# A macaron block on eight cores: tanh in place of SiLU in the second feed-forward pass, another order of loads, new orders on every engine, and no constant products on TensorE

### Which function is being tuned?

```python
def fp4_quant_dequant(x):
    xb = x.reshape(shape[:-1] + (shape[-1] // 16, 16))
    scale = jnp.maximum(jnp.max(jnp.abs(xb), axis=-1, keepdims=True) / 6.0, 1e-12)
    idx = jnp.searchsorted(_MID, jnp.abs(xb / scale))
    return (_GRID[idx] * jnp.sign(xb / scale) * scale).reshape(shape)

def fp4_linear(x, w):
    return jnp.einsum('bsk,nk->bsn', fp4_quant_dequant(x), fp4_quant_dequant(w))

def ffn(x):                                   # 128 -> 352 -> 128
    h = silu(fp4_linear(x, w_gate)) * fp4_linear(x, w_up)
    return fp4_linear(h, w_down)

def attention(x):                             # 16 heads of 8, 4 groups of keys, causal
    q, k, v = split(x @ w_qkv)
    q, k = rope(l2norm(q)), rope(l2norm(k))   # eps 1e-10
    return softmax(q @ k.T / sqrt(8) + causal) @ v @ w_o

x = x + 0.5 * ffn(layernorm(x))
x = x + attention(layernorm(x))
x = x + 0.5 * ffn(layernorm(x))
```

### What was edited?

- In the second pass ScalarE computes tanh(g/2) and VectorE (tanh(g/2) + 1) * g, which is twice SiLU; the first pass doubles in its product with up, and the down weights are scaled by 0.25 instead of 0.5. ScalarE loads tables twice instead of three times, the second time earlier.
- The first tile of x is issued on the queue of the gate weights, right behind their body; the last row of the gate weights moves to ScalarE's queue, and the last row of up behind up's body.
- The mean of w_o and its subtraction go from VectorE to ScalarE; the copies of v and half of the high parts of q and k go from ScalarE to VectorE; other evacuations swap engines.
- All 23 constant products go. The lists of all engines have another order, and the PSUM banks are assigned anew.

```diff
-        s_hdiv = Signal("h_divided", "G" * 10)
+        s_hdiv = Signal("h_divided", "GGGGVGGGGG")
...
-        s_hdeq = Signal("h_quantised", "GGGVGGVGGG")
+        s_hdeq = Signal("h_quantised", "GGGGGGGGGV")
...
-        s_wost = Signal("wo_statistics", "V")
-        s_womean = Signal("wo_mean", "V")
-        s_wocent = Signal("wo_centred", "V")
+        s_womean = Signal("wo_mean", "A")
+        s_wocent = Signal("wo_centred", "A")
...
-        s_x0Te = Signal("x0_evacuated", "AAAA")
+        s_x0Te = Signal("x0_evacuated", "VAAA")
...
-        s_silu = Signal("silu_ready", "A" * 10)
+        s_silu = Signal("silu_ready", "AAAAVVVVVV")
+        s_th = Signal("tanh_ready", "----AAAAAA")
...
-        s_hTe = Signal("h_evacuated", "AVAAAAAAAV")
+        s_hTe = Signal("h_evacuated", "AAAAAAAAVA")
...
-        s_x1T = Signal("x1_ready", "AAAV")
-        s_xout = Signal("out_ready", "AVVA")
+        s_x1T = Signal("x1_ready", "AAAA")
+        s_xout = Signal("out_ready", "AVVV")
...
-        s_v = Signal("v_ready", "AAAA")
+        s_v = Signal("v_ready", "VVVV")
...
-        s_rot = Signal("rotated", "VGGG")
+        s_rot = Signal("rotated", "VGVG")
...
-        s_khi = Signal("k_high", "AAAA")
-        s_qhi = Signal("q_high", "AAAA")
-        s_klo = Signal("k_low", "VGGV")
-        s_qlo = Signal("q_low", "VVVG")
+        s_khi = Signal("k_high", "AAVV")
+        s_qhi = Signal("q_high", "AAVV")
+        s_klo = Signal("k_low", "VVVG")
+        s_qlo = Signal("q_low", "VVVV")
...
-        s_kTe = Signal("kT_evacuated", "VVVV")
-        s_qTe = Signal("qT_evacuated", "AAVV")
+        s_kTe = Signal("kT_evacuated", "AAAV")
+        s_qTe = Signal("qT_evacuated", "AVVV")
...
-        s_pve = Signal("pv_evacuated", "VVVV")
+        s_pve = Signal("pv_evacuated", "VVVA")
...
-        s_oTe = Signal("oT_evacuated", "VVVA")
+        s_oTe = Signal("oT_evacuated", "VVVV")
...
-                   lambda p: hq[:, start_of(p, FP):start_of(p, FP) + PIECES[p][2]], smallest=SCALE_MIN)
...
             sp.dma_start(wraw[0:WP - 1, 0:FP], w_gate[0:whole, :].rearrange("(p c) k -> p (c k)", c=FC)).then_inc(l_gate, 16)
-            sp.dma_start(last_rows(wraw, 0), last_row(w_gate)).then_inc(l_gate, 16)
+            sp.dma_start(x[:, 0:D], x_in[0:P, :]).then_inc(l_x0, 16)
             sp.dma_start(xd[:, 1:NT, :], xv[:, 1:NT, :]).then_inc(l_xrest, 16)
...
-            identity(); attention_constants(); divide_blocks(qw, 0); root_x(0); back_x(0); divide_blocks(qw, 1)
-            dequantise(qw, 0); dequantise(qx, 0); divide_blocks(qw, 2); root_x(1); dequantise(qw, 1); back_x(1)
-            dequantise(qx, 1); root_x(2); back_x(2); dequantise(qx, 2); root_x(3); back_x(3); dequantise(qw, 2)
-            divide_blocks(qh, 0); dequantise(qx, 3); divide_blocks(qh, 1); dequantise(qh, 0); dequantise(qh, 1)
-            divide_blocks(qh, 2); divide_blocks(qh, 3); rope_sin(0); rope_cos(0); dequantise(qh, 2); root_a(0)
-            root_a(1); rope_sin(1); rope_cos(1); rotate(1); rope_sin(2); root_a(2); low_k(1); rope_cos(2); rotate(2)
-            root_a(3); low_k(2); rope_cos(3); hide_later(2); hide_later(3); rope_sin(3); rotate(3); hide_later(4)
-            hide_later(5); low_q(3); root_x(4); hide_later(6); back_x(4); dequantise(qx, 4); hide_later(7)
-            root_x(5); root_x(6); back_x(5); back_x(6); dequantise(qx, 5); dequantise(qx, 6); divide_blocks(qh, 4)
-            root_x(7); divide_blocks(qh, 5); back_x(7); dequantise(qx, 7); divide_blocks(qh, 6); dequantise(qh, 4)
-            dequantise(qh, 5); divide_blocks(qh, 7); divide_blocks(qh, 8); divide_blocks(qh, 9); dequantise(qh, 7)
-            dequantise(qh, 8); dequantise(qh, 9)
+            identity(); attention_constants(); divide_blocks(qw, 0); root_x(0); divide_blocks(qw, 1); back_x(0)
+            dequantise(qx, 0); dequantise(qw, 0); root_x(1); dequantise(qw, 1); root_x(2); back_x(1); back_x(2)
+            root_x(3); dequantise(qx, 1); dequantise(qx, 2); divide_blocks(qw, 2); back_x(3); dequantise(qx, 3)
+            divide_blocks(qh, 0); dequantise(qw, 2); dequantise(qh, 0); divide_blocks(qh, 1); divide_blocks(qh, 2)
+            divide_blocks(qh, 3); dequantise(qh, 1); rope_sin(0); rope_cos(0); dequantise(qh, 2); root_a(0)
+            dequantise(qh, 3); rope_sin(1); root_a(1); rope_cos(1); rotate(1); root_a(2); rope_cos(2); rope_sin(2)
+            root_a(3); rope_cos(3); hide_later(2); hide_later(3); rope_sin(3); rotate(3); hide_later(4); low_k(3)
+            hide_later(5); root_x(4); back_x(4); dequantise(qx, 4); root_x(5); back_x(5); dequantise(qx, 5)
+            hide_later(6); hide_later(7); root_x(6); back_x(6); dequantise(qx, 6); dequantise(qh, 4); root_x(7)
+            back_x(7); divide_blocks(qh, 5); dequantise(qx, 7); divide_blocks(qh, 6); dequantise(qh, 5)
+            divide_blocks(qh, 7); dequantise(qh, 6); divide_blocks(qh, 8); divide_blocks(qh, 9); dequantise(qh, 7)
+            dequantise(qh, 8)
         @block.scalar
         def _(act):
             def load_weights():
                 whole = FC * (WP - 1)
-                act.dma_start(last_rows(wraw, 1), last_row(w_up)).then_inc(l_up, 16)
-                act.dma_start(x[:, 0:D], x_in[0:P, :]).then_inc(l_x0, 16)
+                act.dma_start(last_rows(wraw, 0), last_row(w_gate)).then_inc(l_gate, 16)
                 act.dma_start(wraw[0:WP - 1, FP:2 * FP],
                               w_up[0:whole, :].rearrange("(p c) k -> p (c k)", c=FC)).then_inc(l_up, 16)
+                act.dma_start(last_rows(wraw, 1), last_row(w_up)).then_inc(l_up, 16)
 
             def load_table(n, function):
...
                 act.activation(by_row(cols(wT, n, FP), n), by_chunk(bank(W_BANK[n], FP), n), ACT.Copy,
-                               scale=0.5 if n == 2 else 1.0).then_inc(s_wTe.of(n), 1)
+                               scale=0.25 if n == 2 else 1.0).then_inc(s_wTe.of(n), 1)
...
+            def wo_mean():
+
+                act.wait_ge(l_wo, 16)
+                act.activation(wo_scaled[:, :], wo_sb[:, :], ACT.Copy, scale=-1.0 / D,
+                               accum_out=wo_less[:, 0:1]).then_inc(s_womean.of(0), 1)
+
+            def centre_wo():
+                act.wait_ge(*s_womean.done(0))
+                act.activation(wo_centred[:, :], wo_sb[:, :], ACT.Identity, bias=wo_less[:, 0:1]).then_inc(s_wocent.of(0), 1)
...
+            def gate_tanh(p):
+                act.wait_ge(*s_gate.done(p))
+                act.activation(piece(th, p), bank(G_BANK[p], PIECES[p][2]), ACT.Tanh, scale=0.5).then_inc(s_th.of(p), 1)
...
-            load_weights(); load_table(0, ACT.Silu); evac_x0(0); square_x(0); magnify(qw, 0); magnify(qx, 0)
-            evac_x0(1); evac_x0(2); evac_x0(3); magnify(qw, 1); square_x(1); evac_w(0); square_x(2); evac_x(0)
-            magnify(qx, 1); magnify(qw, 2); magnify(qx, 2); square_x(3); evac_w(1); silu(0); evac_x(1)
-            magnify(qx, 3); silu(1); evac_x(2); silu(2); magnify(qh, 0); evac_x(3); evac_wqkv(); magnify(qh, 1)
-            evac_w(2); silu(3); evac_h(0); evac_x1(0); magnify(qh, 2); evac_qk(0); square_qk(0); square_a(0)
-            magnify(qh, 3); evac_x1(1); load_table(1, ACT.Exp); evac_h(2); square_qk(1); square_a(1); evac_h(3)
-            evac_qk(1); evac_x1(2); evac_v(0); evac_v(1); high_q(0); high_k(0); square_qk(2); square_a(2)
-            evac_qk(2); evac_qk(3); square_a(3); evac_q(0); high_q(1); square_qk(3); high_k(1); evac_v(2); exp(0)
-            evac_q(1); exp(1); high_k(2); evac_v(3); high_q(2); exp(2); exp(3); exp(4); exp(5); exp(6); exp(7)
-            exp(8); high_k(3); high_q(3); exp(9); exp(10); exp(11); square_x(4); exp(12); magnify(qx, 4); exp(13)
-            exp(14); exp(15); exp(16); exp(17); square_x(5); exp(18); square_x(6); exp(19); magnify(qx, 5)
-            magnify(qx, 6); load_table(2, ACT.Silu); silu(4); silu(5); evac_o(3); evac_x(6); square_x(7); silu(6)
-            magnify(qx, 7); magnify(qh, 4); magnify(qh, 5); evac_x(7); magnify(qh, 6); silu(7); silu(8); silu(9)
-            evac_h(4); evac_h(5); evac_h(6); magnify(qh, 7); magnify(qh, 8); magnify(qh, 9); evac_out(0); evac_h(7)
-            evac_h(8); evac_out(3)
+            load_weights(); load_table(0, ACT.Silu); square_x(0); magnify(qw, 0); magnify(qx, 0); evac_x0(1)
+            magnify(qw, 1); evac_x0(2); evac_x0(3); square_x(1); square_x(2); evac_w(0); evac_x(0); square_x(3)
+            magnify(qx, 1); magnify(qx, 2); evac_w(1); silu(0); magnify(qx, 3); evac_x(1); evac_x(2); magnify(qw, 2)
+            silu(1); evac_wqkv(); evac_x(3); wo_mean(); magnify(qh, 0); silu(2); silu(3); load_table(1, ACT.Exp)
+            evac_w(2); evac_h(0); magnify(qh, 1); evac_x1(0); magnify(qh, 2); evac_qk(0); square_qk(0); square_a(0)
+            magnify(qh, 3); evac_h(1); evac_x1(1); evac_h(2); evac_qk(1); square_qk(1); square_a(1); evac_x1(2)
+            high_k(0); evac_h(3); high_q(0); square_qk(2); square_a(2); evac_x1(3); centre_wo(); evac_qk(2)
```

(215 more changed lines are left out.)

33 lines of the change are left out of this document (8 added, 25 removed).

### Where does the old version spend its time?

One profiled execution on the slowest core, in us unless ns is written; L12 is line 12 of the kernel. 1 busy time (PEld: TensorE's weight loads), 2 busy tenths in 40 slices (PEclk: granted clock), 3 DMA queues, 4 the chain that ended last, 5 costly groups with the idle time before them and its releaser, 6 DMA issues.

```text
span 75.8 us, 1426 instructions; the slowest of 8 cores (74.1 to 75.8 us)
## 1 busy us (share of the span) xinstructions
PE 65.2 (86%) x401; PEld 41.6 (55%) x401; DVE 55.8 (74%) x220; ACT 52.4 (69%) x131; POOL 43.2 (57%) x93
## 2 busy tenths in 40 slices
...
DMA packets 1975, 1.35 MB, mean 18 GB/s; under 512 B 320, under 2 KB 1968, under 8 KB 1968
## 3 DMA queue, kind: packets, MB, share of 16 engines
...
q10 hardware_dynamic: 280, 0.25, 1.8%
...
HBM read 1.00 MB, written 0.26 MB: 17 GB/s over the span
## 4 chain that ended last, share of the span: by engine, by line
PE 47%; DVE 17%; issue 15%; POOL 14%; ACT 3%; POOLq 0%; DVEq 0%
PE psum L936 13%; PE psum L924 6%; PE psum L878 5%; PE psum L841 4%; POOL wq L329 3%; PE psum L850 3%; PE psum L832 3%; POOL rstd L336 3%; POOL xq L329 2%; PE psum L944 2%; DVE psum L548 2%; DVE h L626 2%; POOL wa L323 2%; PE psum L818 2%; PE psum L824 1%
## 5 line engine op out<-in xcount | busy, mean ns | idle before, releaser
L507 ACT ACTIVATE probs<-psum 128x1024 f32<-128x1024 f32 x20 | 19.4, 1031 | 0.6 <-PE psum L924 0.6
L778 PE MATMUL psum<-ident 128*128 128x128 f32 x46 | 9.5, 346 | 1.9 <-POOL ident L309 1.9
L336 POOL TENSOR_TENSOR rstd<-vareps,half 128x1 f32<-128x1 f32 x8 | 4.4, 549 | 11.3 <-ACT square L464 11.3
L936 PE MATMUL psum<-probs,v_sb 128*32 128x512 f32 x80 | 10.2, 601 | 0.5 <-DVE o_tok L726 0.4
L778 PEld LDWEIGHTS psum<-ident 128*128 128x128 f32 x46 | 8.4, 256 | 2.4 <-POOL ident L309 1.9
L323 POOL TENSOR_TENSOR ha<-h,hinv 128x352 f32<-128x352 f32 (+2 forms) x10 | 6.6, 667 | 4.7 <-DVE hinv L558 4.5
L391 POOL TENSOR_SCALAR_AFFINE_SELECT probs<-probs 128x1024 f32<-128x1024 f32 x6 | 6.5, 1092 | 1.4 <-ACT probs L507 1.4
L832 PE MATMUL psum<-wT,xT 128*128 128x352 f32 (+2 forms) x20 | 6.8, 430 | 0.5 <-ACT xT L432 0.4
L924 PE MATMUL psum<-qT,kT 32*128 32x512 f32 x40 | 6.5, 493 | 0.7 <-DVE kT L585 0.7
L474 ACT ACTIVATE sg<-psum 128x352 f32<-128x352 f32 (+2 forms) x10 | 3.9, 402 | 3.9 <-PE psum L832 3.9
L329 POOL TENSOR_TENSOR hq<-ht,hscale 128x352 f32<-128x352 f32 (+2 forms) x8 | 5.0, 636 | 2.2 <-DVE ht L574 2.2
...
## 6 DMA issues: line engine op xcount, KB each, us to landing
...
```

What stands on the lines that cost most here:

```text
L336: pool.tensor_tensor(rstd[:, u:u + 1], vareps[:, u:u + 1], half[:, 0:1], ALU.pow).then_inc(s_rstd.of(u), 1)
L507: act.activation(probs[:, at:at + PAIR * J * P], psum[:, first:first + PAIR * 512], ACT.Exp, scale=ATT_SCALE).then_inc(s_exp.of(n), 1)
L778: pe.matmul(bank(place, P), ident[:, :], ident[:, :], start=True, stop=True)
L936: ins = pe.matmul(bank(PV_BANK[t])[g * ROWS:(g + 1) * ROWS, :], cols(v_sb, kt * G + g, ROWS), group_probs(m, g), start=m == FIRST_STEP[t], ...
```

### What were the times without the change?

| what | value |
|---|---|
| device time, median of 3 runs | 77.06 us (76.71 to 77.87) |
| the profiled execution | 77.48 us, span of its slowest core 75.8 us |
| spans of the eight cores | 74.1 to 75.8 us |
| PE / PEld busy | 65.2 us (86%) / 41.6 us (55%) |
| DVE busy | 55.8 us (74%) |
| ACT busy | 52.4 us (69%) |
| POOL busy | 43.2 us (57%) |
| chain that ended last, by engine | PE 47%, DVE 17%, issue 15%, POOL 14%, ACT 3% |
| x, tiles 1 to 3: issue to landing | 4.4 us |
| x, tile 0: issue to landing | 4.2 us |

### Faster or slower?

Change in run time: +4.9%.

The changed kernel takes 80.5 us (median of four, 80.32 to 80.7) against 76.88 us: a ratio of 1.049, 95% interval 1.042 to 1.056. It is slower. The profiled execution took 80.7 us, with spans of 75.5 to 79.0 us on the eight cores (before: 74.1 to 75.8). In this document medians and ranges are of all executions of a kernel and ratios of those in the chip's faster state alone, so a ratio can differ a little from that of the medians beside it.

What follows compares the result with a forecast made beforehand. Bounds: x's arrival, TensorE with exponentials in attention, VectorE's small steps in the tail. 77.06 - 0.9 + 1.4 - 0.8 - 0.3 - 0.2 = 76.3, plus 0.4 for orders: 76.7 us, range 74.8 to 79.2.

Steps and rivals of the forecast that it cites:

- plus 1.4 for a slow head: Head: without constant products TensorE's transposes, centrings and first gate and up products run longer at the lower clock, plus 1.4 us.
- minus 0.3 for single products: Attention: removing the single constant products between real ones, 0.26 us each, gives back perhaps 0.3 us.
- x 0.9 sooner: Head: the first tile of x, issued second on the other queue, should start some 0.9 us earlier on TensorE.
- attention minus 0.8: Attention: nearly full ScalarE loses parts of q and k and copies of v, gains smaller work; 0.8 us off.
- tail minus 0.2: Tail: third table load goes, mostly off the path; VectorE gains passes while piece 4 moves away; together minus 0.2 us.
- orders plus 0.4: Whole kernel: an allowance of 0.4 us added for new orders whose waits could not be seen beforehand.
- The slower case: Tail: gap at 62.89 stays open, TensorE drops, serial transposes and down products cost twice; with slow head 79.3 us.

### Why was the prediction wrong?

The main cause of the loss is TensorE's clock. The change took out all 23 products of the identity with itself, whose results nobody reads. With 26 such products in its gaps (19 in the first 14 us, seven between 22 and 38) the changed kernel takes 77.44 us, 1.007 of the kernel before (1.003 to 1.011), where without them it was 1.049. From the other side, the kernel before without its own products takes 80.82 us instead of 76.75. What is left with the 26, 0.5 us, is the new orders, the moved work and the products' own time; the other 3.1 us of the 3.6 are the clock. The prediction said 76.7 us, at most 79.2.

It went wrong in two steps of about 2 us each. It priced the missing products at plus 1.4 for a slow head and minus 0.3 for single products, plus 1.1 together; they cost 3.1 us. And it priced everything else (x 0.9 sooner, attention minus 0.8, tail minus 0.2, orders plus 0.4) at minus 1.5 together; with the clock held by the 26 products that came out at plus 0.5.

- *The clock at the head costs 1.4 us.* The mechanism was right, the term too small. Without products the two matmuls of a first gate product take 1.40 us instead of 0.86, and they stay so until about 17 us. The first record of the full clock stands at 15.6 to 18.5 us in the changed kernel, at 7.9 to 11.6 in the kernel before and at 5.5 to 9.1 with 26 products. From the first look at the up weights to the first exponential a core needs 28.2 us in the changed kernel and 26.3 with 26 products, so the clock takes 1.9 us of this stretch; in the kernel before, taking its products out costs 2.9 (25.2 to 28.1). The prediction named the transposes, the centrings and the first gate and up products, with no count behind its 1.4. The slow level lasted longer than that: on the slowest core TensorE is busy without a break from 14 to 19 us (5.00 of 5.00), most of it at the lower level, and it is itself what everything waits for, as the chain of waits of core 1 shows, changed kernel first, then with 26 products (start, us, what):

```profile
13.48 1.19 PE psum L847 x2
14.68 1.17 PE psum L856 x2
15.85 0.21 PE psum L839
16.06 0.64 PE psum L808 x2
```
```profile
13.33 0.60 PE psum L853 x2
13.93 0.05 issue
13.98 0.83 PE psum L862 x2
14.80 0.11 PE psum L845
14.91 0.33 PE psum L814 x2
```

  The same four groups of products (gate, up, a transpose, the centring of the attention weights) end at 16.70 us in the first and at 15.24 in the second, from starts 0.15 us apart. The prediction also read the trace of the kernel before a little wrongly: the ten matmuls that took 2.34 us at 7.80 are five products of two passes each, so 234 and 128 ns are the price of a pass, not of a product. The ratio of the two, which carried its argument, stays.

- *Single products between real ones give 0.3 us back when they go.* Wrong sign, and the step that was missed altogether: they held the level later on. In the changed kernel some cores fall to a granted clock of 0.50 after the head, core 7 from 39 to 42 us, core 1 from 27 to 30. It costs core 7 2.0 us among its exponentials (24.8 against 22.8 us), and since the slowest core is the time, one fallen core is enough: in all four executions the longest core was a fallen one. With seven products between 22 and 38 us, and none at the head, no core fell and the kernel took 79.28 us instead of 80.5. The Trainium skill, "TensorE: Matmul & The Clock Gate", Part 1, has the array's clock halved by a gate that watches how busy TensorE has been; the two levels here agree (1.40 against 0.77 us for the same pair, granted clock 0.50 in a fall). For drops in the middle of a kernel the Trainium skill, same page, "Why this matters for your kernels", names idle gaps between bursts of matmuls. Here the traces show falls without a long gap too: core 7 fell at 39 us after gaps of at most 0.78 us, in a stretch (36 to 39 us) where TensorE was busy 1.95 of 3 us.

- *The slower case: the gap that five products filled at 62.89 us stays open, and the tail runs at half speed.* This is what the kernel before does without its products: seven of eight cores fall at 66 to 68 us, and the last part takes 20.1 us instead of 18.9, so 1.2 us more, and 2.7 on the core that stayed down longest. It is not what the changed kernel does: none of the eight cores of its trace fell there. Its order puts a down product and transposes of piece 4 in that place; that this is the reason was not tested. The case was priced at 79.3 us, 2.6 above the forecast, and the 80.5 measured came from other places: the longer slow head, the falls between 27 and 42 us, and gains that did not come.

- *x 0.9 us earlier.* TensorE starts on it 0.7 to 2.5 us earlier, core by core, yet at most 0.6 us of that is left one step on: VectorE begins on the up weights at 7.2 us instead of 7.8 (median), and on the slowest core it stood 2.04 us waiting for their landing with x in hand. Even that 0.6 need not come from x: the kernel before without its products, with its old order of loads, begins at 7.2 us too. In the changed kernel with 20 products, moving the scale, inverse and division of x ahead of the up weights gave nothing (ratio to the kernel before 1.030, 1.021 to 1.039, against 1.025, 1.020 to 1.031, without that move). No run puts the old order of loads back alone, so its own worth stays unmeasured.

- *Attention minus 0.8 us.* Nothing: 22.85 us before, 22.8 after on every core that did not fall. ScalarE did lose work, and got waits for it. In this stretch ScalarE of a core that did not fall waited 0.9 us before and 1.8 after, so the work that left it, about 0.9 us, was as forecast, and what was missed is the wait. 0.77 us of it is for a division by VectorE: ScalarE's list has two squares, then two operations on the divided x, then the next exponentials, which stand behind them (core 2):

```profile
50.09 0.48 ACT L419 ACTIVATE psum<-xa 128x128 f32<-128x128 f32 x2 [0.77 <-DVE xa L568]
50.82 3.77 ACT L512 ACTIVATE probs<-psum 128x1024 f32<-128x1024 f32 x4 [0.24 <-PE psum L939]
```

- *Tail minus 0.2 us.* The right sign, at twice the size: 18.5 instead of 18.9 us from the last exponential on, minus 0.4. No run takes its parts from one another. That the third table load could go agrees with the Trainium skill, "ScalarE: Activation LUTs", "Table sets: the hidden batching unit", where exp and tanh are of one set; the trace has two loads after, three before.

- *Orders, plus 0.4 us.* This term can't be measured alone. With 26 products the first exponential starts at 33.7 us (median of the cores) instead of 33.0, although x was there sooner: the stretch from the up weights to the first exponential is 1.1 us longer than before (26.3 against 25.2), and the weights are taken up 0.6 us sooner. How much of this is the orders and how much the products' own time is open.

So the step that failed first is the balance of the products: priced at plus 1.4 and minus 0.3 us, they are worth 3.1 us in the changed kernel and 4.1 in the one before. The second is the gain of x and of the attention, priced at 1.7 us together, of which the trace shows nothing at the end of the exponentials. What exactly sets off a fall is not settled: in the same run some cores with the same order fell and others did not. That products in the gaps prevent it is shown: with the seven between 22 and 38 us no core fell in four executions, and with the 26 none in ten.
